# The last units of a two-layer graph kernel: bank contents entered ahead of the products, spare units divided anew, one unit normalised inside the loop, one by tiles

## Chip, cores and metric

The kernel runs on one core of one Trainium2 chip. The metric is the device time of one execution in microseconds (us); the median of three runs of the kernel before is 2025.52 us (2024.88 to 2029.13).

## What is computed

A graph with 6250 nodes of 128 channels and 100,000 edges, sorted by receiver, passes two layers. Each layer multiplies a row gathered per edge with a filter made from the edge's length, adds the products up by receiver, and ends in a dense stage per node with the input added and a normalisation:

```
x = _layernorm(x + _L0_gnn_ref(...))     # h = x @ W_lin.T; messages = h[senders] * ef
                                         # agg = segment_sum(messages, receivers)
                                         # shifted_softplus(agg @ Wm1 + bm1) @ Wm2 + bm2
x = _layernorm(x + _L1_gnn_ref(...))     # xs, xv = x @ W_up; four kinds of message
                                         # out = segment_sum(...) @ W_out
```

## The kernel before, in words

**Tiling.** The padded edges are 196 halves of 512 edges (4 chunks of 128). For each half, POOL (GpSimd) issues four indirect DMAs, one for each chunk, that fetch the senders' rows from a table in HBM into one of four slots of `sent` (`gather`, L554); before half n it waits until the messages of half n-4 are made. A few chunks come over SP and ACT by rows instead. TensorE (PE) makes the filter of a half in PSUM, VectorE (DVE) multiplies it with the gathered rows (`msg`), PE adds up the messages by receiver with a one-hot matrix (L979, `window_sums`), and DVE adds that window to `sums` (L1337, `add_window`).

**The dense stage of layer 0.** The nodes are 13 units of four tiles of 128 rows; the last unit has one tile of 106. For each unit: `first_unit` (PE, L1064: Wm1) needs the finished sums; `cap_unit` (DVE, L1470); `unit_soft_log` (ACT, L744 and L746: Exp, Ln); `max_unit` (DVE, L1477); `second_unit` (PE: four products with Wm2 L964, a bias matmul L966, and the unit's old features added by an identity matmul, L1069 in `add_features`, all into one bank); `statistics` (DVE, L1486 and L1490); `root` (ACT, L753 and L756); `normed_unit` (DVE, L1497, writes `x_sb`); `turn_new` (PE transposes, L1084); `copy_turned` (DVE, L1510); `up_unit` (PE, L1093: W_up); `copy_rows` (DVE, L1515, into `sums`); then SP stores the unit to the table of layer 1 (L683).

**The order of work** is written out by hand in each engine's program; no scheduler moves anything. Receivers are sorted, so eleven units (`early`, units 0 to 10) have their sums before the last half and pass the dense stage inside the loop over halves, each step a fixed number of halves after the unit's last one. The last two (`late`: b, a full unit, and c, the one with 106 rows) have to wait for the last half; they pass in `finish0`, together with the steps left of the eleventh unit, a (`early[-1]`): its normalisation, turn, up product and copy.

**Spare units on ACT.** ACT's program has no branch for the case that the receivers don't fit the sorted plan. It goes through all 13 units once more (`served`, pairs of Exp and Ln on whatever `unit_in` holds), in three groups around the steps of b and c: four before their Exp and Ln, three between these and `root`, six behind `root`. DVE lets them go by counting up a semaphore, and waits for the first group before it writes to the same buffers for b and c. Behind the third group stand `all_roots` (L762, L765), a load of the Silu table (L857) and layer 1's first activation (L865).

**Layer 1.** Its first gather waits until all 13 units of the table are stored (`s_table`). Filters take the chain PE L1035, ACT L865, PE L1041, ACT L872, PE L1053 and L1057 for each pair of halves. `output_unit` (PE) of a unit takes products with two weights (L1155, 16 instructions of two passes for a full unit's four tiles and two weights, 8 rows in the trace) and then `add_features` (L1069); `statistics`, `root` and `done_unit` (L1497) follow, and SP stores the rows. The last two units come after the last half here too (`finish1` on DVE).

## Time and profile before

| what | value |
|---|---|
| median of three runs | 2025.52 us |
| the profiled execution | 2020.94 us |
| its span in the trace | 2018.9 us |
| PE busy | 1646.4 us (82%), mean granted clock 0.87 of full speed |
| DVE busy | 1406.5 us (70%) |
| ACT busy | 642.7 us (32%) |
| POOL busy | 1475.4 us (73%) |
| DMA | 151.32 MB, mean 75 GB/s |

The profiled execution took 2 us more than its span (work around the span that the trace does not hold) and 4.6 us less than the median. Busy shares are means over the two layers; between the layers, from about 1009 to 1038 us in the trace, and at the end, from about 1997 us, the engines work one after the other. "The granted clock" is the share of full speed at which TensorE ran: 1.00 is 2.4 GHz and 0.50 is 1.2 GHz.

### The profile page before, as it was taken

What the parts mean: (1) busy time and instruction counts of PE and PEld (TensorE: products, weight loads), DVE (VectorE), ACT (ScalarE), POOL (GpSimd) and SP (SyncE); (2) the same over time, 40 slices, a digit from 0 to 9 for tenths busy, and PEclk for the clock granted to TensorE, in tenths of its full rate; (3) what the DMA queues carried; (4) which work ended last, traced back from release to release, by engine and by line L of the source; (5) the groups of instructions that cost most, each with busy time, mean ns of one, the idle gap of its engine ahead of it and who ended that gap; (6) DMA issues with size and microseconds to landing.
All of it is one profiled execution on the core that took longest, in us unless ns stands there. A gap on an engine that the chain in (4) does not pass through costs nothing.

```text
span 2018.9 us, 39761 instructions
## 1 busy us (share of the span) xinstructions
PE 1646.4 (82%) x10130; PEld 1225.8 (61%) x10130; DVE 1406.5 (70%) x3184; ACT 642.7 (32%) x975; POOL 1475.4 (73%) x1587
## 2 busy tenths in 40 slices
PE   4877787877788788888779878888888888998886
PEld 4665565665566666655546656666666666666565
DVE  5785655657566667666658777787777777777876
ACT  3554444444444444444341111121121122121211
POOL 5777777777777777777737777777777777777774
PEclk8788878889788878888969899899999999889988
DMA  7322223222222322222412222222222222222232
GB/s 198 105 81 81 82 81 87 81 81 81 81 81 82 84 82 81 82 81 82 117 38 58 58 60 59 59 58 58 59 59 59 59 59 58 58 60 59 59 108 44
DMA packets 105034, 151.32 MB, mean 75 GB/s; under 512 B 36700, under 2 KB 65030, under 8 KB 104702
## 3 DMA queue, kind: packets, MB, share of 16 engines
q0 software_dynamic: 49888, 101.54, 18.8%
q1 hardware_dynamic: 52528, 44.62, 7.3%
q10 hardware_dynamic: 2384, 2.54, 0.4%
q8 instruction: 87, 1.43, 0.3%
q14 instruction: 147, 1.20, 0.2%
HBM read 135.33 MB, written 13.21 MB: 74 GB/s over the span
## 4 chain that ended last, share of the span: by engine, by line
POOL 67%; issue 23%; PE 5%; DVE 3%; DMA 2%; ACT 1%; SPq 0%; DVEq 0%; ACTq 0%
POOL sent L554 67%; PE bank L964 1%; DMA sent<-up_table,senders 1%; PE bank L979 1%; DMA x_sb<-in_x 0%; PE bank L1069 0%; PE bank L1016 0%; DMA radial_embedding<-basis 0%; PE bank L1041 0%; PE bank L1035 0%; PE bank L966 0%; DMA sent<-h_table,senders 0%; DVE msg L1373 0%; PE bank L926 0%; DMA basis<-near_lengths 0%
## 5 line engine op out<-in xcount | busy, mean ns | idle before, releaser
L554 POOL DMA_INDIRECT sent<-h_table,senders x776 | 732.8, 944 | 256.8 <-issue 234.8
L554 POOL DMA_INDIRECT sent<-up_table,senders x768 | 724.7, 944 | 263.1 <-issue 231.9
L979 PE MATMUL bank<-onehot,msg 128*128 128x128 f32 x4704 | 717.6, 309 | 115.3 <-DVE msg L1408 107.1
L979 PEld LDWEIGHTS bank<-onehot,msg 128*128 128x128 f32 x4704 | 639.3, 216 | 283.2 <-DVE msg L1408 180.3
L964 PE MATMUL bank<-Wf_sb,hid 128*128 128x128 f32 x1568 | 258.3, 316 | 174.9 <-DVE msg L1373 173.4
L964 PEld LDWEIGHTS bank<-Wf_sb,hid 128*128 128x128 f32 x1568 | 227.0, 223 | 199.5 <-DVE msg L1373 196.7
L1373 DVE TENSOR_TENSOR msg<-bank,sent 128x512 f32<-128x512 f32 x196 | 135.4, 691 | 289.8 <-issue 245.9
L1324 DVE TENSOR_TENSOR onehot<-relT,bank 128x512 f32<-128x512 f32 x392 | 265.6, 677 | 11.0 <-PE bank L979 10.6
L1389 DVE TENSOR_TENSOR dots<-sent,bank 128x384 f32<-128x384 f32 x196 | 108.6, 554 | 214.3 <-DMA sent<-up_table,senders 212.0
L785 ACT ACTIVATE soft<-soft 128x512 f32<-128x512 f32 x196 | 122.7, 626 | 383.6 <-DVE soft L1344 383.6
L872 ACT ACTIVATE h<-bank,cols 128x512 f32<-128x512 f32 x98 | 67.3, 687 | 379.7 <-PE bank L1041 248.5
L865 ACT ACTIVATE h<-bank,cols 128x512 f32<-128x512 f32 x98 | 67.1, 684 | 335.5 <-PE bank L1035 219.7
L1344 DVE TENSOR_SCALAR soft<-bank,cols 128x512 f32<-128x512 f32 x196 | 145.2, 741 | 16.2 <-PE bank L1016 11.4
L1016 PE MATMUL bank<-basis,Wf_sb 50*128 50x256 f32 x784 | 143.5, 497 | 13.5 <-ACT basis L778 13.5
L1353 DVE SCALAR_TENSOR_TENSOR hid<-bank,cols,soft 128x512 f32<-128x512 f32 x196 | 145.8, 744 | 9.9 <-ACT soft L787 9.9
L1337 DVE TENSOR_TENSOR sums<-sums,bank 128x128 f32 (+1 forms) x392 | 135.2, 345 | 22.5 <-PE bank L979 14.1
L1053 PEld LDWEIGHTS bank<-w_sb,h 64*128 64x128 f32 x1568 | 98.6, 193 | 83.6 <-issue 63.0
L787 ACT ACTIVATE soft<-soft,half_const 128x512 f32<-128x512 f32 x196 | 141.4, 721 | 6.4
L1041 PE MATMUL bank<-h,w_sb 128*128 128x512 f32 x196 | 115.9, 677 | 14.7 <-ACT h L865 14.5
L1016 PEld LDWEIGHTS bank<-basis,Wf_sb 50*128 50x128 f32 x784 | 84.1, 231 | 65.1 <-issue 41.3
L1035 PE MATMUL bank<-emb_in,w_sb 16*128 16x512 f32 x196 | 112.8, 656 | 12.2 <-ACT h L872 10.0
L1053 PE MATMUL bank<-w_sb,h 64*128 64x128 f32 x1568 | 117.6, 291 | 0.0
(145 smaller groups left out, 1431.0 us busy)
## 6 DMA issues: line engine op xcount, KB each, us to landing
basis<-in_edge_weight SPq DMA_DIRECT2D x196, 100.0 KB
by_rows_sp<-h_table SPq DMA_DIRECT2D x1024, 0.5 KB
by_rows_sp<-up_table SPq DMA_DIRECT2D x1024, 0.5 KB
by_rows_act<-up_table ACTq DMA_DIRECT2D x1024, 0.5 KB
sent<-h_table,senders POOLq DMA_INDIRECT x776
sent<-up_table,senders POOLq DMA_INDIRECT x768
basis<-near_lengths SPq DMA_DIRECT2D x196, 16.0 KB
radial_embedding<-basis SPq DMA_DIRECT2D x196, 16.0 KB
```

The costliest lines, as they stand in the source:

```text
L554: pool.indirect_dma_start(sent[:, n % SLOTS, j, :], None, table, bass.IndirectOffsetOnAxis(pick, 0))\
L785: a.activation(tile_, tile_, ACT.Exp).then_inc(sm[n[0]], 1)
L787: a.activation(tile_, tile_, ACT.Ln, scale=0.5, bias=half_const[:, :])\
L964: t_.matmul(out_bank[0:rows, j, :], lhs(j), weight, start=(j == 0), stop=False, skip_group_check=True)
L979: last = t_.matmul(ps[:, k, :], msg[:, p, j, k * P:(k + 1) * P], onehot[:, p, j, :], start=(j == 0), stop=(j == HALF_CHUNKS - 1))
L1016: last = t_.matmul(filtA[q.slot][:, cs], Wf1_sb[rows, :], basis[rows, q.pair_slot, cs], start=True, stop=True, skip_group_check=True)
L1053: t_.matmul(filt1[q.slot][:, j, :], h2[rows, g, j * P:(j + 1) * P], w2_sb[rows, :], start=(j == 0), stop=False, skip_group_check=True)
L1324: v.tensor_tensor(onehot[:, p], by_chunk(relT, h).rearrange("p (j a) -> p j a", a=1) .broadcast_to([P, HALF_CHUNKS, WINDOW]), numbers[p].r ...
L1337: v.tensor_tensor(here, here, ps[:, 0:outputs, :], ALU.add).then_inc(sm["added"], 1)
L1344: v.tensor_scalar(soft[:, p, :], filtA[h.slot][:, :], bf1_c, EXP_CAP, ALU.add, ALU.min)\
L1353: v.scalar_tensor_tensor(out=hid[:, p, :], in0=filtA[h.slot][:, :], scalar=bf1_s, in1=soft[:, p, :], op0=ALU.add, op1=ALU.max)\
L1373: v.tensor_tensor(msg[:, p, :, 0:P], filtB[0], sent[:, h.slot], ALU.mult)\
```

## The change

Five things change, all by hand in the programs of PE, DVE and ACT:

1. `served` is cut after two and after five units, not after four and seven: ACT goes through two spare units before the steps of b and c, three between, eight behind.
2. `add_features` becomes `features`, which starts the accumulation in the bank instead of ending it. `second_unit` finds features and bias in the bank (`ahead_of_second`) and ends with its products. In `finish0` PE enters them for b and c before it waits for their hidden values; in the loop it waits for these first. The filter products of layer 0 keep their order.
3. In `output_unit` of layer 1 the features go first, before the wait for the last sums.
4. The eleventh unit, a, is normalised by DVE inside the loop (`early_at(h.rel - 11)` without its exception), ahead of the last two window sums; in `finish0` PE turns it before the first products of b and c, and its up product and copy come ahead of b's second products and statistics.
5. b is normalised by tiles: a new semaphore `s_tiles` counts them, and PE turns each as it comes (`turn_tiles`).

The first `finish0` below is PE's, the second DVE's.

```diff
-    served = units[:4], units[4:7], units[7:]
+    served = units[:2], units[2:5], units[5:]
...
-        def products(out_bank, n_tiles, rows, lhs, weight, which):
+        def bias_onto(out_bank, n_tiles, rows, which, start, stop):
+            return t_.matmul(out_bank[0:rows, 0:n_tiles, :], ones_bf[0:3, 0:rows],
+                             bias3[0:3, which:which + 1, :].broadcast_to([3, n_tiles, P]),
+                             start=start, stop=stop, skip_group_check=True)
+        def products(out_bank, n_tiles, rows, lhs, weight, start, stop):
...
+        def ahead_of_second(u, out_quads):
+            features(out_quads, u)
+            bias_onto(out_quads, u.tiles, u.rows, 1, False, False)
...
+        def turn_tiles(u, out_bank):
+            for t in range(u.tiles):
+                pe.wait_ge(s_tiles, t + 1)
+                last = t_.transpose(out_bank[:, t * P:t * P + u.rows], row_tile(u, t),
+                                    ident[0:u.rows, 0:u.rows])
+            last.then_inc(dense0["turned"], 1)
...
         def finish0():
             a, b, c = early[-1], late[0], late[1]
+            turn_new(dense0, a, bank[3])
             first_unit(dense0, b, bank[0])
             first_unit(dense0, c, bank[1])
-            turn_new(dense0, a, bank[3])
+            up_unit(dense0, a, quads[3])
+            ahead_of_second(b, quads[6])
+            ahead_of_second(c, quads[7])
             second_unit(dense0, b, quads[6])
             second_unit(dense0, c, quads[7])
-            up_unit(dense0, a, quads[3])
-            turn_new(dense0, b, bank[0])
+            turn_tiles(b, bank[0])
             turn_new(dense0, c, bank[1])
...
         def output_unit(sm, u, out_quads):
+            if sm is dense1_any:
+                pe.wait_ge(L1["added"], halves)
+            features(out_quads, u)
             wait(pe, L1["added"], complete[u.rel] if sm is dense1 else halves)
...
-            add_features(out_quads, u).then_inc(sm["second"], 1)
+            last.then_inc(sm["second"], 1)
...
         def finish0():
             a, b, c = early[-1], late[0], late[1]
+            copy_turned(dense0, a, bank[3])
             dve.wait_ge(dense0_any["soft_l"], len(served[0]))
             cap_unit(dense0, b, bank[0])
             cap_unit(dense0, c, bank[1])
-            normed_unit(a, quads[3])
+            copy_rows(dense0, a, quads[3])
             max_unit(dense0, b, bank[0])
             max_unit(dense0, c, bank[1])
             dve.wait_ge(dense0["hidden"], len(units))
             for u in served[1] + served[2]:
                 dve.sem_inc(dense0_any["capped"], 1)
-            copy_turned(dense0, a, bank[3])
             statistics(dense0, b, quads[6])
             statistics(dense0, c, quads[7])
-            copy_rows(dense0, a, quads[3])
-            normed_unit(b, quads[6])
+            dve.wait_ge(dense0["inverse"], b.rel + 1)
+            for t in range(b.tiles):
+                v.tensor_scalar(row_tile(b, t), quads[6][0:b.rows, t, :],
+                                mean_var[0:b.rows, b.rel, t, 0:1], inverse[0:b.rows, b.rel, t:t + 1],
+                                ALU.subtract, ALU.mult).then_inc(s_tiles, 1)
+            dve.sem_inc(dense0["normed"], 1)
             normed_unit(c, quads[7])
...
             u = early_at(h.rel - 11)
-            if u is not None and u is not early[-1]:
+            if u is not None:
                 normed_unit(u, quads[3])
```

**PE between the layers.** In the rows below bank0 and bank1 hold the first products of b and c, bank6 and bank7 their second ones, and bank3 belongs to a. Before:

```order
L979 MATMUL bank5<-onehot,msg 128x128 x4
L1064 MATMUL bank0<-sums,Wm1_sb 128x512
L1064 MATMUL bank1<-sums,Wm1_sb 128x106
L1084 MATMUL bank3<-ident,x_sb 128x128 x4
L964 MATMUL bank6<-Wm2_sb,unit_in 128x128 x4
L966 MATMUL bank6<-bias3,ones_bf 128x512
L1069 MATMUL bank6<-x_sb,ident 128x512
L964 MATMUL bank7<-Wm2_sb,unit_in 106x128
L966 MATMUL bank7<-bias3,ones_bf 106x128
L1069 MATMUL bank7<-x_sb,ident 106x128
L1093 MATMUL bank3<-W_up_sb,unit_T 128x128 x4
L1084 MATMUL bank0<-ident,x_sb 128x128 x4
```

The same place in the changed kernel (the numbers of lines are its own: L1094 is a turn, L1069 the first product, L1111 the up product, L1074 features, L962 bias, L970 products, L1102 the turn by tiles):

```order
L983 MATMUL bank5<-onehot,msg 128x128 x4
L1094 MATMUL bank3<-ident,x_sb 128x128 x4
L1069 MATMUL bank0<-sums,Wm1_sb 128x512
L1069 MATMUL bank1<-sums,Wm1_sb 128x106
L1111 MATMUL bank3<-W_up_sb,unit_T 128x128 x4
L1074 MATMUL bank6<-x_sb,ident 128x512
L962 MATMUL bank6<-bias3,ones_bf 128x512
L1074 MATMUL bank7<-x_sb,ident 106x128
L962 MATMUL bank7<-bias3,ones_bf 106x128
L970 MATMUL bank6<-Wm2_sb,unit_in 128x128 x4
L970 MATMUL bank7<-Wm2_sb,unit_in 106x128
L1102 MATMUL bank0<-ident,x_sb 128x128 x4
```

The turn of a, its up product, and features and bias of b and c now stand ahead of b's second products.

**DVE at the end of the loop and behind it.** Before (the two `sums<-sums` at the top are the last two windows):

```order
L1337 TENSOR_TENSOR sums<-sums,bank4 128x128
L1337 ISA
L1337 TENSOR_TENSOR sums<-sums,bank5 128x128
L1470 TENSOR_SCALAR unit_in<-bank0,cols 128x512
L1470 TENSOR_SCALAR unit_in<-bank1,cols 128x106
L1497 TENSOR_SCALAR x_sb<-bank3,mean_var,inverse 128x128 x4
L1477 SCALAR_TENSOR_TENSOR unit_in<-bank0,cols,unit_in 128x512
L1477 SCALAR_TENSOR_TENSOR unit_in<-bank1,cols,unit_in 128x106
L1510 COPY unit_T<-bank3 128x512
L1486 BN_STATS stats<-bank6 128x6 x4
L1490 BN_AGGR mean_var<-stats 128x2 x4
```

In the changed kernel:

```order
L1524 TENSOR_SCALAR x_sb<-bank3,mean_var,inverse 128x128 x4
L1443 TENSOR_LOAD bases
L1364 ISA
L1364 TENSOR_TENSOR sums<-sums,bank4 128x128
L1364 ISA
L1364 TENSOR_TENSOR sums<-sums,bank5 128x128
L1537 COPY unit_T<-bank3 128x512
L1497 TENSOR_SCALAR unit_in<-bank0,cols 128x512
L1497 TENSOR_SCALAR unit_in<-bank1,cols 128x106
L1542 TENSOR_SCALAR sums<-bank3 128x512
L1504 SCALAR_TENSOR_TENSOR unit_in<-bank0,cols,unit_in 128x512
L1504 SCALAR_TENSOR_TENSOR unit_in<-bank1,cols,unit_in 128x106
```

The four normalising rows of a moved ahead of the last two windows, and its two copies ahead of b's hidden values and statistics.

**PE at the end of layer 1.** bank7 is b's output, bank0 c's. Before, and then in the changed kernel:

```order
L1155 MATMUL bank7<-W_outA,sums 128x128
L1155 MATMUL bank7<-W_outB,sums 128x128
L1069 MATMUL bank7<-x_sb,ident 128x512
L1155 MATMUL bank0<-W_outA,sums 106x128
L1155 MATMUL bank0<-W_outB,sums 106x128
```

```order
L983 MATMUL bank4<-onehot,msg 128x128 x8
L983 MATMUL bank5<-onehot,msg 128x128 x8
L1074 MATMUL bank7<-x_sb,ident 128x512
L1181 MATMUL bank7<-W_outA,sums 128x128
L1181 MATMUL bank7<-W_outB,sums 128x128
```

The features of b stand between the last window's matmuls and b's products, and no longer behind these.

## Rows read from the trace of the kernel before

**Rows 1.** The page's gathers of layer 1: busy us, mean ns; idle before, of it issue.

```profile
L554 POOL DMA_INDIRECT sent<-up_table,senders x768 | 724.7, 944 | 263.1 <-issue 231.9
```

**Rows 2.** Timeline of POOL: start, us, engine, line, operation, idle before.

```profile
1008.13 0.94 POOL L554 DMA_INDIRECT sent<-h_table,senders  x1 [0.30 <-issue]
1038.16 0.94 POOL L554 DMA_INDIRECT sent<-up_table,senders  x1 [29.09 <-DMA up_table<-sums]
```

**Rows 3.** Timeline of ACT between the layers.

```profile
1011.00 0.21 ACT L756 ACTIVATE inverse<-inverse 128x4 f32<-128x4 f32 x1
1012.34 0.63 ACT L744 ACTIVATE unit_in<-unit_in 128x512 f32<-128x512 f32 x1 [1.13 <-DVEq L1626]
1020.85 0.63 ACT L744 ACTIVATE unit_in<-unit_in 128x512 f32<-128x512 f32 x1 [0.51 <-DVEq L1539]
1026.57 0.30 ACT L753 ACTIVATE inverse<-mean_var,eps 128x4 f32<-128x4 f32 x1 [1.79 <-DVE mean_var L1490]
1027.61 0.61 ACT L744 ACTIVATE unit_in<-unit_in 128x512 f32<-128x512 f32 x1
1035.70 1.28 ACT L857 ACT_TABLE_LOAD   x1
1038.14 0.69 ACT L865 ACTIVATE h<-bank,cols 128x512 f32<-128x512 f32 x1 [1.16 <-PE bank L1035]
```

**Rows 4.** Timeline of DVE between the layers.

```profile
1014.35 0.29 DVE L1337 TENSOR_TENSOR sums<-sums,bank 128x128 f32 x1 [0.67 <-PE bank L979]
1017.57 0.99 DVE L1470 TENSOR_SCALAR unit_in<-bank,cols 128x512 f32<-128x512 f32 x2 [2.93 <-ACT unit_in L746]
1018.48 1.36 DVE L1497 TENSOR_SCALAR x_sb<-bank,mean_var,inverse 128x128 f32<-128x128 f32 x4
1025.23 0.89 DVE L1486 BATCH_NORM_STATS2 stats<-bank 128x6 f32<-128x128 f32 x4 [2.81 <-PE bank L1069]
1027.88 0.69 DVE L1515 TENSOR_SCALAR sums<-bank 128x512 f32<-128x512 f32 x1 [0.74 <-PE bank L1093]
1028.48 1.68 DVE L1497 TENSOR_SCALAR x_sb<-bank,mean_var,inverse 128x128 f32<-128x128 f32 x5
1030.59 0.86 DVE L1510 COPY unit_T<-bank 128x512 f32<-128x512 f32 x2 [0.43 <-PE bank L1084]
```

**Rows 5.** Timeline of PE between the layers; the last row from inside layer 0.

```profile
1014.70 1.33 PE L1064 MATMUL bank<-sums,Wm_sb 128*128 128x512 f32 x4 [0.48 <-DVE sums L1337]
1020.58 2.08 PE L964 MATMUL bank<-Wm_sb,unit_in 128*128 128x128 f32 x8
1023.12 2.08 PE L1069 MATMUL bank<-x_sb,ident 128*128 128x512 f32 x2
1031.34 2.50 PE L1093 MATMUL bank<-W_up_sb,unit_T 128*128 128x128 f32 x10 [0.69 <-DVE unit_T L1510]
...
371.94 1.06 PE L964 MATMUL bank<-Wf_sb,hid 128*128 128x128 f32 x8
```

**Rows 6.** Stretches: from:to, length, then PE, PEld, DVE, ACT, POOL busy, granted clock.

```profile
1016.10:1019.80 3.70, 0.00 (x0) 0.00 (x0) 2.23 (x7) 2.82 (x6) 0.00 (x0) 1.00 0.00 0
1020.50:1027.00 6.50, 6.50 (x20) 4.32 (x20) 2.56 (x13) 4.23 (x8) 0.00 (x0) 0.50 0.00 0
```

**Rows 7.** Timeline of DVE and POOL at the start of layer 1.

```profile
1062.62 0.28 DVE L1408 TENSOR_TENSOR msg<-bank,dot 128x128 f32<-128x128 f32 x1
1068.15 0.94 POOL L554 DMA_INDIRECT sent<-up_table,senders  x1 [0.30 <-issue]
```

**Rows 8.** Timeline of PE and DVE at the end, and a stretch as in rows 6.

```profile
2002.82 3.26 PE L979 MATMUL bank<-onehot,msg 128*128 128x128 f32 x16 [2.27 <-DVE msg L1408]
2006.73 0.77 PE L1155 MATMUL bank<-W_outA,sums 128*128 128x128 f32 x2 [0.66 <-issue]
2011.33 0.89 DVE L1486 BATCH_NORM_STATS2 stats<-bank 128x6 f32<-128x128 f32 x4 [4.71 <-PE bank L1069]
...
2006.70:2010.00 3.30, 3.27 (x15) 3.30 (x16) 0.00 (x0) 0.00 (x0) 0.00 (x0) 0.50 0.06 10
```

33 lines of the change are left out of this document (19 added, 14 removed).

## The prediction

> **What bounds the kernel now.** I read the page first, then the timelines of single engines between the layers and at the end, then stretches with the clock. The page's row for layer 1's gathers [rows 1] shows POOL busy for 724.7 us and between gathers for 231.9 us, with one large wait left over: 29.09 us between the last gather of layer 0 and the first of layer 1 [rows 2]. POOL starts a gather every 1.25 us and inside the layers waits for almost nothing. So whatever the change does inside the loops (features and bias ahead of the products for the early units, ten of them before a) is covered by POOL, and I cost it at nothing: were POOL not the bound, it would still be the same instructions in another order. What counts is the stretch in which POOL waits, and the end, where PE works alone. Each us out of the 29.09 moves all of layer 1 forward, as long as the filters of layer 1 keep up.
>
> The stretch before, step by step: the last window is added at 1014.35 [rows 4], b's and c's first products run from 1014.70 [rows 5]; DVE could take them at about 1015.8 but stands until 1017.57 for ACT, which goes through four spare pairs from 1012.34 [rows 3, 4]. Hidden values are ready when PE starts b's second products at 1020.58; products, bias and features run at half clock (0.50, 1.2 GHz) [rows 5, 6], so statistics start at 1025.23 and root at 1026.57 [rows 3, 4]. DVE then is late by itself: it waits for a's up product, copies it at 1027.88, and normalises b only at 1028.48. The turned b is copied at 1030.59, and the first gather follows 7.57 us later.
>
> **1. Spare pairs, and a inside the loop.** Four pairs take 1012.34 to about 1017.54, 1.30 us each; two end at 1014.94. What is late next is PE. DVE now normalises a (1.36 us, the same row as at 1018.48 [rows 4]) ahead of the last two windows. Its inverse is ready at 1011.21 [rows 3], before DVE gets there at about 1012.9, so this is no wait, but it occupies DVE until 1014.3, and the two adds and their register loads follow: I put the last add 0.4 us later. PE turns a meanwhile. First products then start at 1015.1; b's two passes are some 1.0 of the 1.33 us [rows 5], so DVE caps b at 1016.15 instead of 1017.57: **1.4 us gained** (bounds 1.0 and 1.75, with a delay of the last add of 0.8 or none). From there to the second group of spare pairs (1020.85) the same instructions run in 3.28 us; a's copy (0.69 us) takes the place that a's normalising had in the wait for ACT. The second group starts at 1019.4.
>
> **2. Second products.** PE now goes from the first products to a's up product (8 passes) at 1016.4, then to features and bias of b and c, then to the products. At full clock 8 passes are 1.06 us (last row of [rows 5]), and features of 512 columns half of the 2.08 us of 1023.12, so PE is through with features and bias at 1019.0, when b's hidden values come (1019.1). Eight passes: statistics at about 1020.4, root possible at 1021.8 (1.34 us behind, as now). That is almost 5 us sooner than before, but ACT is in the second group: three pairs, 3.9 us from 1019.4. **Root comes at 1023.35, bound by ACT: 3.2 us gained** in all up to here, of which 1.6 us of PE's gain stay unused.
>
> **3. Copy of a out of the way.** From root to the usable inverse ACT takes 0.55 us; now DVE has nothing in front of it, and normalises b at 1023.9 instead of 1028.48. The gain grows to 4.5 us.
>
> **4. Tiles.** Before, 2.11 us pass from the start of normalising b to the copy of the turned b [rows 4]. With turns behind each tile, only the last turn is left behind the fourth tile, and it lies beside DVE's own row for c (1.68 less 1.36, 0.32 us): 1.72 us, 0.4 gained. The three more counts and waits are not in the trace; between nothing and 0.1 us each, since PE gets a tile only every 0.34 us and has time for them. The gain is **4.9 us**.
>
> **5. Up products and stores** of b and c are unchanged: 7.57 us. The ten passes at 1031.34 took 2.50 us, at half clock; I leave them so, since PE is nearly idle before them in both kernels. At full clock they would be 1.2 us less, the low end. First gather at 1033.3.
>
> **6. Can layer 1 follow?** ACT has eight spare units behind root now. Root to third group is 1.04 us, third group to table load 8.09 us [rows 3], two pairs more 2.6 us: table load at 1035.1, first Silu at 1036.4 at the latest, instead of 1038.14. So the filter chain moves by only 1.7 us where the gathers move by 4.9. The cover: the gather at 1068.15 is the first of half 6 and needs the messages of half 2, which ended at 1062.90 [rows 7], 5.25 us of slack; 3.2 are used, 2 left. The later halves have more. Cost nothing.
>
> **7. The end.** The last window's matmuls end at 2006.08, products start at 2006.73, statistics at 2011.33 [rows 8]. Features now run in the gap, but as PE runs in order and the clock is at 0.50 there (features up to 2.08 us), they don't fit into 0.65 us: the same work starts 0.65 us sooner, without a hole. Gain between 0.3 (if the clock comes back at the same moment as before) and 0.65; I take **0.6**.
>
> **Sum:** 4.9 + 0.6 = 5.5 us. The profiled execution would go from 2020.94 to 2015.4 (span 2013.4), and the median, which lay 4.6 above it, from 2025.5 to **2020.0**. That is 0.27%; a measurement of this kernel can tell about 0.2% (4 us) from no change.
>
> **Rival A: the array is slow at the new place.** The 1.06 us of step 2 rests on the full clock, and no row shows PE in this order. Before, the clock was still 1.00 through the idle 1016.1 to 1019.8 and fell to 0.50 when the products had begun [rows 6]; with that hole filled I expect it to stay up until b's products are done. Against that: the stretch from 1012.9 on has short holes. If it is at 1.2 GHz, features and bias of b and c take 3.5 us (2.08, 0.6, and 0.8 for c) and the products 2.08, so that root comes at 1024.5, and with a's up product slow as well at 1025.5: 1.1 to 2.1 us back. Time 2021.1 to 2022.1. The Trainium skill, "TensorE: Matmul & The Clock Gate", Part 4, states that PE transposes do not count as busy for the clock. By that rule the turn of a leaves a hole in what keeps the clock up, and this rival is what it would make of the change; no row here separates turns from products. Chance 0.15.
>
> **Rival B: the transition gains, the end takes some back, and nothing can be told.** The last window and b's outputs took 3.26 and 4.58 us at mixed clock [rows 8]. From 8 passes at 1.06 or 2.08 us they would be some 2.0 and 3.0 at full clock, 3.8 and 5.5 at half: 2.9 less or 1.5 more than now. The state there hangs on what PE did before, and this moves. With the worse end the gain is 4.0, and with a last add that is 0.4 later still 3.6: 2021.9, within 0.2%. Chance 0.17, with every smaller miss of steps 1 to 4.
>
> **Rival C, slower: the filter chain takes POOL's place.** ACT's two added pairs stand right ahead of layer 1's first Silu. Beyond the 5.25 us of slack each us that the chain is later than now is lost on all gathers from half 6 on. It decides from a first Silu at 1043.4 (1038.14 + 5.25); were root not earlier at all, the two pairs would put it at 1039.5, still covered. To be slower by over 0.2% it would have to come at about 1048: with 4 us lost and the end's 0.6 kept, 2029.6. For it speaks that PE runs this chain at half clock and that ACT is late already by my own sum; against it the 7 us between. Chance 0.03. That the change doesn't do what it says is excluded by the order of instructions shown above.
>
> **How the numbers follow.** The forecast has 0.65: 5.5 us, from 4.05 up to 8.4 (up products at full clock, or a good end: 5.5 + 2.9). Rival A is partly above 4.05 us of gain (0.08) and partly below (0.07). Faster by over 0.2%: 0.65 + 0.08 = 0.73. Within 0.2%: 0.07 + 0.17 = 0.24, less 0.01 for a small loss; slower 0.04 with rival C. The range goes from 2025.5 - 8.3 = 2017.2 to rival A's bad case with a bad end, 2023.2.
>
> **What would show it.** Right: POOL's wait between the layers is 24 us, not 29; ACT goes through its second group into root without a pause; b's normalising starts within 1 us of root; granted clock 1.00 until b's second products are done; no wait of POOL for messages in layer 1; first Silu about 2 us earlier while PE waits for ACT before it; at the end no hole between the last window and features. Wrong: b's second products at 2.08 us (rival A); an idle of POOL on messages at half 6 (rival C); root released by DVE's moments and not by ACT's own queue; last window added later than 1015.

## The result, and the profile after

The changed kernel takes 2021.08 us (median of 9 runs, 2019.1 to 2023.35), the kernel before 2026.31 us (9 runs, 2024.88 to 2029.13). The ratio is 0.9972 with a 95% interval of 0.9963 to 0.9981: by the ratio 5.7 us less, between 3.8 and 7.5 (the two medians differ by 5.2). So the kernel is faster, by about 0.28% (0.19% to 0.37%).

The profiled execution of the changed kernel took 2020.73 us, its span 2018.3, against 2020.94 and 2018.9 before. So the two traces differ by only 0.6 us where the runs differ by 5.7: the traced execution of before was 4.6 us quicker than its median, and that of the changed kernel is at its own. The first lesson is in that: here two spans can't be subtracted, while stretches between the same two events can be compared. The page of the changed kernel, busy time by engine and then the gathers of layer 1, which answer to [rows 1]:

```profile
PE 1661.7 (82%) x10130; PEld 1237.7 (61%) x10130; DVE 1400.7 (69%) x3184; ACT 643.0 (32%) x975; POOL 1479.0 (73%) x1587
...
L554 POOL DMA_INDIRECT sent<-up_table,senders x768 | 726.4, 946 | 260.4 <-issue 231.9
```

The timeline of the changed kernel on POOL, then ACT, DVE and PE between the layers (start, us, engine, line, operation, idle before and what ended it):

```profile
1010.38 0.95 POOL L554 DMA_INDIRECT sent<-h_table,senders  x1 [0.30 <-issue]
1037.63 0.95 POOL L554 DMA_INDIRECT sent<-up_table,senders  x1 [26.31 <-DMA up_table<-sums]
...
1014.92 0.63 ACT L744 ACTIVATE unit_in<-unit_in 128x512 f32<-128x512 f32 x1 [4.04 <-DVEq L1657]
1026.92 0.72 ACT L746 ACTIVATE unit_in<-unit_in,half_const 128x512 f32<-128x512 f32 x1
1027.55 0.28 ACT L753 ACTIVATE inverse<-mean_var,eps 128x4 f32<-128x4 f32 x1
1039.82 0.69 ACT L865 ACTIVATE h<-bank,cols 128x512 f32<-128x512 f32 x1
...
1014.64 0.69 DVE L1400 TENSOR_TENSOR msg<-bank,sent 128x512 f32<-128x512 f32 x1 [3.76 <-issue]
1017.86 0.29 DVE L1364 TENSOR_TENSOR sums<-sums,bank 128x128 f32 x1 [0.85 <-PE bank L983]
1020.39 0.99 DVE L1497 TENSOR_SCALAR unit_in<-bank,cols 128x512 f32<-128x512 f32 x2 [1.09 <-PE bank L1069]
1024.88 0.89 DVE L1513 BATCH_NORM_STATS2 stats<-bank 128x6 f32<-128x128 f32 x4 [1.26 <-PE bank L970]
1028.10 1.36 DVE L1572 TENSOR_SCALAR x_sb<-bank,mean_var,inverse 128x128 f32<-128x128 f32 x4 [1.51 <-ACT inverse L756]
1030.03 0.87 DVE L1537 COPY unit_T<-bank 128x512 f32<-128x512 f32 x2 [0.25 <-PE bank L1102]
...
1015.67 2.05 PE L983 MATMUL bank<-onehot,msg 128*128 128x128 f32 x8 [3.52 <-DVE sums L1364]
1018.37 2.31 PE L1069 MATMUL bank<-sums,Wm_sb 128*128 128x512 f32 x4
1023.69 1.38 PE L970 MATMUL bank<-Wm_sb,unit_in 128*128 128x128 f32 x10
1030.78 2.50 PE L1111 MATMUL bank<-W_up_sb,unit_T 128*128 128x128 f32 x10 [0.50 <-DVE unit_T L1537]
```

POOL's wait is 26.31 us, not 29.09 [rows 2] and not the 24 I had written. ACT goes out of its second group (1026.92) into root (1027.55) without a pause, and b is normalised 0.55 us later. But the last window, the row at 1015.67, and b's first products take 2.05 and 2.31 us, half-clock prices (the first products took 1.33 before [rows 5]); the page's busy time of PE is 1661.7 us and was 1646.4, and that of DVE hardly moved. The stretches of the changed kernel, columns as in [rows 6], show where the clock went:

```profile
1012.20:1014.40 2.20, 0.00 (x0) 0.00 (x0) 0.00 (x0) 0.00 (x0) 0.00 (x0) 1.00 0.32 30
1014.50:1021.40 6.90, 5.73 (x21) 4.70 (x22) 4.33 (x11) 2.81 (x5) 0.00 (x0) 0.51 0.01 2
1021.50:1025.10 3.60, 3.56 (x21) 2.17 (x19) 1.80 (x4) 2.95 (x7) 0.00 (x0) 1.00 0.24 73
```

All engines wait for the last gathered rows, PE until 1015.67; the granted clock is 1.00 in the first part of that wait, about half (0.51 in the row) from about 1014.6 to 1021.4, and back at 1.00 for the second products (1.38 us; 2.08 before).

The end of the changed kernel, PE and then DVE:

```profile
2004.42 3.68 PE L983 MATMUL bank<-onehot,msg 128*128 128x128 f32 x16 [3.48 <-DVE msg L1435]
2007.94 1.02 PE L1074 MATMUL bank<-x_sb,ident 128*128 128x512 f32 x2
...
2010.80 0.89 DVE L1513 BATCH_NORM_STATS2 stats<-bank 128x6 f32<-128x128 f32 x4 [2.14 <-PE bank L1181]
```

From the end of the last window (2008.10) to b's statistics 2.70 us pass; before it was 5.25 (2006.08 to 2011.33 [rows 8]). The features row costs 1.02 us, the price at full clock: the clock had fallen at about 2004.45 and was back at 2007.86, before PE came to the place of the old hole.

**The accounts of the two traces.** The moment at which every trace can be laid on the others is z, the start of DVE's last message of layer 0 (L1400 above, 1014.64; before 1012.06). z comes 2.58 us later, 2.25 of it because POOL's last gather comes later (1010.38, not 1008.13 [rows 2]); from z to the first gather of layer 1 it is 22.99 us instead of 26.10, 3.11 less; the 768 gathers of layer 1 span 1.73 more, and the last landing 0.4; from the last rows to the end it is 16.45 instead of 18.65, 2.2 less. 2.58 - 3.11 + 1.73 + 0.4 - 2.2 = -0.6. POOL's pace (946 ns a gather instead of 944) hides most of the gain of 5.3 in these two traces. It goes with the execution and not with the kernel: the same program run again (e1) spans 957.67 us over layer 1's gathers, the kernel before again (e5) 959.60.

### The profile page after: what moved, and what is told of

It reads as the page before. It is cut to its first block, busy times and chain, and to the rows that moved or that the text cites. A ratio compares the mean times of both kernels' runs of the same rounds, so it can differ in the third digit from the quotient of the medians.

```text
span 2018.3 us, 39762 instructions
## 1 busy us (share of the span) xinstructions
PE 1661.7 (82%) x10130; PEld 1237.7 (61%) x10130; DVE 1400.7 (69%) x3184; ACT 643.0 (32%) x975; POOL 1479.0 (73%) x1587
## 4 chain that ended last, share of the span: by engine, by line
POOL 69%; issue 23%; PE 3%; DMA 2%; DVE 2%; ACT 0%; SPq 0%; DVEq 0%; POOLq 0%; ACTq 0%
POOL sent L554 69%; DMA sent<-up_table,senders 1%; PE bank L970 0%; PE bank L983 0%; DMA x_sb<-in_x 0%; PE bank L926 0%; DMA radial_embedding<-basis 0%; DMA basis<-near_lengths 0%; PE bank L918 0%; DVE dot L1426 0%; PE bank L1020 0%; PE bank L1074 0%; DVE msg L1421 0%; DVE onehot L1351 0%; PE bank L1111 0%
## 5 line engine op out<-in xcount | busy, mean ns | idle before, releaser
L983 PE MATMUL bank<-onehot,msg 128*128 128x128 f32 x4704 | 729.1, 313 | 103.5 <-DVE msg L1435 95.9
L983 PEld LDWEIGHTS bank<-onehot,msg 128*128 128x128 f32 x4704 | 648.1, 218 | 270.1 <-DVE msg L1435 162.2
L970 PE MATMUL bank<-Wf_sb,hid 128*128 128x128 f32 x1568 | 258.9, 317 | 173.5 <-DVE msg L1400 171.8
L970 PEld LDWEIGHTS bank<-Wf_sb,hid 128*128 128x128 f32 x1568 | 228.7, 224 | 197.4 <-DVE msg L1400 194.5
L1400 DVE TENSOR_TENSOR msg<-bank,sent 128x512 f32<-128x512 f32 x196 | 135.3, 691 | 289.9 <-issue 241.4
L1046 PE MATMUL bank<-h,w_sb 128*128 128x512 f32 x196 | 123.4, 716 | 16.3 <-ACT h L865 16.1
```

What stands on the lines that cost most here:

```text
L970: last = t_.matmul(out_bank[0:rows, j, :], lhs(j), weight, start=start and j == 0, stop=stop and j == n_tiles - 1, skip_group_check=True)
L983: last = t_.matmul(ps[:, k, :], msg[:, p, j, k * P:(k + 1) * P], onehot[:, p, j, :], start=(j == 0), stop=(j == HALF_CHUNKS - 1))
L1046: t_.matmul(bank[0][:, :], w1_sb[:], h1[:, g, :], start=True, stop=True)\
L1400: v.tensor_tensor(msg[:, p, :, 0:P], filtB[0], sent[:, h.slot], ALU.mult)\
```

## The experiments

Theory 1 was my own sum with the clock named: the transition is shorter by some 4.7 us, and what the changed trace lacks of it is one execution's clock. Theory 2 (the rival): the slow array belongs to the change. Later runs asked where the end's gain comes from, what a and the early features are worth, and what is left. The runs were timed in three groups (e1 to e4; e5 to e8; e9 to e12), the second on another chip than the other two, each beside runs of the kernel before, which took 2021.52, 2024.21 and 2021.59 us. Medians can be compared within a group, ratios with care between them. Each run has one trace, and most parts of the change are worth less than the intervals of the ratios are wide, so what a part is worth is read from stretches of the traces and not from the times. Durations below are in us from z; those of the end are from the start of the last half's first product with the gathered rows (DVE, `dots`).

| run | b capped | root | b normalised | first gather | last window of layer 1 takes | window's end to statistics | to the end | ratio to before, 95% |
|---|---|---|---|---|---|---|---|---|
| before | 5.51 | 14.51 | 16.42 | 26.10 | 3.26 | 5.25 | 18.65 | |
| before again (e5) | 5.52 | 14.15 | 15.12 | 23.91 | 2.78 | 5.75 | 18.58 | 0.9998 (0.9989 to 1.0007) |
| changed | 5.75 | 12.91 | 13.46 | 22.99 | 3.68 | 2.70 | 16.45 | 0.9972 (0.9963 to 0.9981) |
| e1 again | 4.14 | 11.26 | 11.81 | 21.35 | 3.78 | 3.67 | 17.55 | 0.9980 (0.9971 to 0.9989) |
| e2 served 4, 3, 6 | 5.52 | 12.63 | 13.19 | 22.71 | 3.67 | 2.70 | 16.49 | 0.9982 (0.9973 to 0.9991) |
| e3 a in finish0 | 5.65 | 14.42 | 15.27 | 24.30 | 3.79 | 3.62 | 17.48 | 0.9983 (0.9974 to 0.9993) |
| e4 features behind hidden | 5.14 | 12.26 | 12.81 | 22.16 | 3.78 | 2.83 | 16.74 | 0.9982 (0.9973 to 0.9991) |
| e6 features last in layer 1 | 4.15 | 11.26 | 11.82 | 21.32 | 3.78 | 5.80 | 19.62 | 0.9990 (0.9981 to 0.9999) |
| e7 entered before last window | 4.15 | 11.26 | 11.82 | 21.34 | 3.41 | 2.70 | 16.19 | 0.9970 (0.9959 to 0.9982) |
| e8 whole unit turned | 5.24 | 12.36 | 12.91 | 23.07 | 2.05 | 2.70 | 14.72 | 0.9978 (0.9969 to 0.9987) |
| e9 hole kept | 5.75 | 12.86 | 13.41 | 22.94 | 2.05 | 3.63 | 15.72 | 0.9986 (0.9977 to 0.9995) |
| e10 spares early | 5.08 | 10.92 | 11.48 | 21.00 | 2.64 | 3.76 | 16.49 | 0.9964 (0.9951 to 0.9978) |
| e11 both | 4.14 | 9.98 | 10.53 | 20.07 | 2.05 | 2.70 | 14.79 | 0.9957 (0.9943 to 0.9970) |
| e12 both, kept busy | 5.32 | 11.32 | 11.89 | 20.36 | 3.57 | 2.70 | 16.25 | 0.9963 (0.9950 to 0.9977) |

**e1: the changed kernel once more.** No edit.

> The changed kernel again, unchanged, as the base of this group. I measure in each profile the stretch from the start of the last layer-0 message (DVE, the multiplication that waits for the last gathered rows) to the first gather of layer 1: 26.1 us in the profile of before, 23.0 us in that of the changed kernel. Theory 1 (the prediction's sum: ACT's second group of spare pairs binds root): 23.0 us when TensorE is at half clock at the last window, about 21.3 us when it is at full clock there; the time is 5 to 6 us below before. Theory 2 (the gain came from how the two profiles happened to fall, and the transition gives only some 3 us): 3 us below before.

DVE, then POOL, and the stretch with the clock:

```profile
1012.37 0.69 DVE L1400 TENSOR_TENSOR msg<-bank,sent 128x512 f32<-128x512 f32 x1 [0.72 <-DMA sent<-h_table,senders]
1016.51 0.99 DVE L1497 TENSOR_SCALAR unit_in<-bank,cols 128x512 f32<-128x512 f32 x2 [0.54 <-PE bank L1069]
...
1033.72 0.94 POOL L554 DMA_INDIRECT sent<-up_table,senders  x1 [24.34 <-DMA up_table<-sums]
...
1012.40:1020.90 8.50, 8.08 (x48) 5.54 (x47) 6.09 (x15) 5.58 (x10) 0.00 (x0) 1.00 0.11 33
```

The clock is 1.00 for 8.5 us, and the turn of a lies in that stretch. 21.35 us, and a wait of 24.34: theory 1's number for the stretch. The time doesn't decide: by the ratio 4.0 us below before (2.2 to 5.9), between the 5 to 6 of theory 1 and the 3 of theory 2. What the first trace lacked, 1.64 us, goes with the clock: the traces whose transition is the same program fall in two groups, 22.99 and 22.94 (changed, e9) and 21.35 and 21.32 (e1, e6).

What sets the groups apart lies one half earlier. In e1 a's second products in the loop ran at half clock (2.08 us for eight passes), so a's statistics kept DVE until 0.72 us ahead of z, and PE went into the last window without a pause. In the changed trace the same products took 1.16 us; then DVE stood 3.76 us and PE 3.52, and the clock fell. The other traces are alike. With a's second products at half clock (before, before again, e1, e6, e12) PE's pause before the last window of layer 0 is 0 to 0.35 us, and the window runs at full clock. With them at full clock and nothing put into the pause (changed, e2, e3, e4, e8, e9, e10) it is 1.87 us in e2 and 3.10 to 3.52 in the others; the clock fell inside the pause or, in e3 and e8, up to half a microsecond behind it, and the window took 1.62 to 2.05 us instead of 1.13 to 1.16 (e5, e7, e11, e12). So in these traces the transition is slow where PE had been quick just before it.

**e5: the kernel before once more.** No edit.

> The kernel before once more, to see how its own stretch and end vary with the clock. Theory 1 (the hole of 3.9 us on TensorE between first and second products lets the clock fall every time): stretch from last message to first gather 25 to 26.5 us, second products at half clock (2.08 us for 8 passes), whatever the state at the last window. Rival: the half clock at the second products was chance, and the stretch is some 23 us in this run, so the change gains only 1 to 2 us there.

Its PE and POOL:

```profile
1024.50 1.92 PE L964 MATMUL bank<-Wm_sb,unit_in 128*128 128x128 f32 x8
1033.73 1.38 PE L1093 MATMUL bank<-W_up_sb,unit_T 128*128 128x128 f32 x10 [0.69 <-DVE unit_T L1510]
...
1039.67 0.95 POOL L554 DMA_INDIRECT sent<-up_table,senders  x1 [27.24 <-DMA up_table<-sums]
```

The second products are near the half-clock price again, but the up products are at full clock: 1.38 us against 2.50 [rows 5]. So before varies too, 26.10 and 23.91: theory 1's 25 to 26.5 failed and the rival's 23 was missed as well. Of the difference of 2.19 us, 0.36 is there at root, 0.94 more at b's normalising (a's up product ran at full clock, so DVE was rid of a's copy sooner), and 0.89 lies behind the copy of b. The gain of the transition is 4.8 us from the first trace of before to e1, and 2.6 from e5 to e1. The mean of the traces with an unchanged transition (changed, e1, e6, e9: 22.15) is 2.9 below the mean of before's two (25.0).

**e2: spare units cut as before.**

```diff
-    served = units[:2], units[2:5], units[5:]
+    served = units[:4], units[4:7], units[7:]
```

> The changed kernel with the spare units cut as before (four, three, six). Theory 1: two more pairs stand in front of b's and c's caps, so the stretch grows by 1.4 us and the time by 1.4 us when TensorE is at full clock; the first Silu comes some 1.2 us earlier, which nobody needs. Theory 2: at half clock the first products of b and c are ready only when four pairs are done anyway (4 x 1.28 = 5.1 us after the last message against 5.7 us), so that part gains nothing: 0.0 us.

The cap on DVE:

```profile
1019.07 0.99 DVE L1497 TENSOR_SCALAR unit_in<-bank,cols 128x512 f32<-128x512 f32 x2 [0.86 <-ACT unit_in L746]
```

It is released by ACT at z + 5.52, to a hundredth where before had it. At full clock PE allows it at 4.14 (e1): the new division is worth 1.38 us there. With half-clock first products, as in the first trace (5.75), PE is as late as ACT, and the division is worth nothing. Both theories were right, each for one state of the clock. The time doesn't tell it from e1 (0.9982 and 0.9980). ACT has two pairs fewer behind root here, and its first Silu stands at z + 22.51 against 25.18 in the changed trace, which is more than the 1.2 I expected.

**e3: a normalised and turned in finish0, as before**, with features and bias of b and c still ahead.

```diff
-            turn_new(dense0, a, bank[3])
             first_unit(dense0, b, bank[0])
             first_unit(dense0, c, bank[1])
-            up_unit(dense0, a, quads[3])
+            turn_new(dense0, a, bank[3])
...
             second_unit(dense0, c, quads[7])
+            up_unit(dense0, a, quads[3])
...
             cap_unit(dense0, c, bank[1])
-            copy_rows(dense0, a, quads[3])
+            normed_unit(a, quads[3])
...
-            if u is not None:
+            if u is not None and u is not early[-1]:
                 normed_unit(u, quads[3])
```

> The changed kernel with unit a normalised behind the loop as before, its up product behind b's and c's second products and its copy behind their statistics; features and bias stay ahead, spare units stay 2, 3, 8. Theory 1: the last windows are added 0.4 to 0.9 us earlier, but b's normalising stands behind a's copy again, which needs PE's up product; with features already in the bank the up product comes early enough that the copy is done before root's answer, so the net change is small: 0.0 to 0.5 us faster. Rival: the copy holds b as before, 1.3 us slower.

PE, and then ACT at root:

```profile
1020.90 1.11 PE L1094 MATMUL bank<-ident,x_sb 128*128 128x128 f32 x4 [2.04 <-DVE x_sb L1524]
1021.81 1.91 PE L1074 MATMUL bank<-x_sb,ident 128*128 128x512 f32 x2
...
1027.36 0.30 ACT L753 ACTIVATE inverse<-mean_var,eps 128x4 f32<-128x4 f32 x1 [1.57 <-DVE mean_var L1517]
```

Theory 1 fell. PE now stands 2.04 us for a's turn, since DVE caps b and c first; features come behind it at half clock, b's second products only at z + 11.88, and root is released by DVE's moments. 24.30 us, 1.36 later than e9, whose first products were about as slow (22.94). The rival had the size but only part of the way: most of it is root, 1.56 us later, and 0.30 is the copy; the up products, at 2.16 instead of 2.50, give some back. The time doesn't show it (0.9983 against e1's 0.9980). This is the part of the change on which the next ones rest: features ahead of the products pay only if PE reaches them.

**e4: features and bias behind hidden, in finish0 alone.**

```diff
+            wait(pe, dense0["hidden"], b.upto())
             ahead_of_second(b, quads[6])
-            ahead_of_second(c, quads[7])
             second_unit(dense0, b, quads[6])
+            wait(pe, dense0["hidden"], c.upto())
+            ahead_of_second(c, quads[7])
```

> The changed kernel with features and bias of b and c entered only after PE has waited for their hidden values (same instructions, same banks). Theory 1: statistics come 1.4 us later at full clock, and moments then just when ACT ends its second group: 0 to 0.3 us slower; at half clock 2.7 us later and root late by 1 to 2 us. Rival: root is bound by PE, 1.4 us slower at full clock too.

ACT and DVE:

```profile
1024.08 0.72 ACT L746 ACTIVATE unit_in<-unit_in,half_const 128x512 f32<-128x512 f32 x1
1024.71 0.28 ACT L753 ACTIVATE inverse<-mean_var,eps 128x4 f32<-128x4 f32 x1
...
1023.17 0.89 DVE L1515 BATCH_NORM_STATS2 stats<-bank 128x6 f32<-128x128 f32 x4 [2.39 <-PE bank L970]
```

From cap to statistics it is 5.58 us instead of 4.27 (e1: 4.14 to 8.41), 1.3 more. Root doesn't move: 7.12 us behind the cap, as in e1 (7.12; changed trace 7.16), because ACT's three spare pairs end there. So the part of the change that gave it its name is worth nothing between the layers in these traces, as long as a is out of the way, ACT has three pairs and PE is at full clock for these products; the case at half clock, for which I expected 1 to 2 us, did not come up.

**e10: one pair more is taken ahead of b.** DVE lets the first group go one half sooner, so that four pairs fit where two did, and two stay in the middle.

```diff
-    served = units[:2], units[2:5], units[5:]
+    served = units[:4], units[4:6], units[6:]
...
-            if h.rel == halves + 3:
-                for u in served[0]:
-                    dve.sem_inc(dense0_any["capped"], 1)
...
+            if h.rel == halves + 2:
+                for u in served[0]:
+                    dve.sem_inc(dense0_any["capped"], 1)
```

> The changed kernel with the spare units cut four, two, seven, and the first four let go one half earlier (with a's statistics, before DVE waits for the last gathered rows). If ACT's second group binds root, as the prediction has it and the traces show (root 0.03 us behind the last spare pair), root moves from 11.26 us after the last message to 9.8 or 10.0 us, where DVE's moments bind it, and the stretch to the first gather from 21.34 us to 19.9 us at full clock; the first Silu from 23.5 to 21 us. Time 1.4 us below the changed kernel. Rival: something else holds b (its tiles, its copy), stretch unchanged at 21.3 us.

ACT:

```profile
1010.03 0.61 ACT L744 ACTIVATE unit_in<-unit_in 128x512 f32<-128x512 f32 x1
...
1024.48 0.28 ACT L753 ACTIVATE inverse<-mean_var,eps 128x4 f32<-128x4 f32 x1
```

The first pair runs at 1010.03, 3.5 us ahead of z (1013.56), where the changed kernel had it 0.28 behind. Root comes 5.84 us behind the cap, not 7.12: one pair, 1.28 us. It still starts as soon as ACT's last pair ends (no idle in its row), so ACT binds it and not yet DVE's moments. The stretch is 21.00 us and not 19.9, since the last window was at half clock here; e11 below has 20.07 at full clock. The ratio is 0.9964, against 0.9986 for e9 in the same group, with intervals that just overlap.

**e8: b normalised and turned as a whole unit.**

```diff
-            turn_tiles(b, bank[0])
+            turn_new(dense0, b, bank[0])
...
-            for t in range(b.tiles):
-                v.tensor_scalar(row_tile(b, t), quads[6][0:b.rows, t, :],
...
+            normed_unit(b, quads[6])
```

> The changed kernel with b normalised as a whole and turned as a whole. Theory 1: from the start of b's normalising to the copy of the turned b 2.3 us instead of 1.94 us (0.4 us slower; before it was 2.11). Rival: the per-tile handshake costs what it saves, 1.94 us.

DVE:

```profile
1029.32 1.68 DVE L1524 TENSOR_SCALAR x_sb<-bank,mean_var,inverse 128x128 f32<-128x128 f32 x5 [1.70 <-ACT inverse L756]
1031.89 0.86 DVE L1537 COPY unit_T<-bank 128x512 f32<-128x512 f32 x2 [0.89 <-PE bank L1094]
```

2.57 us from normalising to the copy, where I had put 2.3, against 1.93 in the changed trace, both with turns at half clock: the tiles are worth 0.64 there. At full clock it was 2.11 before [rows 4] and is 1.79 in e4 and e12: 0.3.

**e6: layer 1's features last, as before.**

```diff
-            if sm is dense1_any:
-                pe.wait_ge(L1["added"], halves)
-            features(out_quads, u)
             wait(pe, L1["added"], complete[u.rel] if sm is dense1 else halves)
...
-            last.then_inc(sm["second"], 1)
+            t_.matmul(out_quads[0:u.rows, 0:u.tiles, :], ident[0:u.rows, 0:u.rows],
+                      x_sb[0:u.rows, u.rel * UNIT_TILES:u.rel * UNIT_TILES + u.tiles, :],
+                      start=False, stop=True, skip_group_check=True).then_inc(sm["second"], 1)
```

> The changed kernel with the features of layer 1 behind the products, as before. Theory 1 (only the 0.65 us hole is filled): from the last message's start to b's statistics 0.3 to 0.7 us longer than the 9.0 to 10.0 us of the runs with features first. Theory 2 (the hole behind the last window also puts off the return of the full clock by several us): 11 us, 1 to 2 us longer, and the granted clock comes back 3 to 4 us behind the end of the last window instead of within 1.5 us.

The traces of e1 and e6 reach the end in the same phase: both last windows take 3.78 us. Stretches of e1, then of e6, with the granted clock behind POOL's column:

```profile
1998.60:2002.40 3.80, 3.78 (x17) 3.78 (x18) 0.29 (x1) 0.00 (x0) 0.00 (x0) 0.50 0.02 4
2002.40:2004.10 1.70, 1.70 (x4) 0.67 (x3) 0.42 (x1) 0.00 (x0) 0.00 (x0) 0.50 0.00 0
2004.20:2006.20 2.00, 2.00 (x19) 2.00 (x19) 0.13 (x1) 0.00 (x0) 0.00 (x0) 0.98 0.03 8
```

```profile
1998.60:2002.30 3.70, 3.70 (x16) 3.43 (x16) 0.22 (x1) 0.00 (x0) 0.00 (x0) 0.50 0.00 0
2002.40:2007.30 4.90, 4.32 (x17) 3.91 (x18) 0.42 (x1) 0.00 (x0) 0.00 (x0) 0.50 0.01 3
2007.50:2008.10 0.60, 0.60 (x4) 0.34 (x3) 0.00 (x0) 0.00 (x0) 0.00 (x0) 0.91 0.00 0
```

With features in the hole the clock is back at about 2004.3, with the hole left open (4.32 of 4.90 us busy) at about 2007.6. Statistics stand 10.02 and 12.15 us behind the last half's first product: 2.1 us, where I had put 0.6. The times agree in direction (0.9990 against 0.9980 for e1 and, in the same group, 0.9978 for e8 and 0.9970 for e7), with intervals that overlap.

A second pair meets the end alike, with the clock falling inside the last window: e5 (features last, hole open) and e10 (features in the hole):

```profile
2006.49 2.78 PE L979 MATMUL bank<-onehot,msg 128*128 128x128 f32 x16 [2.45 <-DVE msg L1408]
...
1999.48 2.64 PE L983 MATMUL bank<-onehot,msg 128*128 128x128 f32 x16 [2.61 <-DVE msg L1435]
```

In e5 the clock fell 1.12 us into the window (2007.61) and came back 6.8 us later, in e10 1.28 us into it (2000.76) and 3.4 us later. From the last half's first product to statistics it is 11.10 and 8.97 us: 2.1 again. Over all traces with this program's end (changed, e1 to e4, e8, e10) the last stretch is 14.72 to 17.55 us, over the three with features last (before, e5, e6) 18.58 to 19.62.

**e9: features first in the bank, but behind the wait for the last sums**, so that order and hole are taken apart.

```diff
-            if sm is dense1_any:
-                pe.wait_ge(L1["added"], halves)
-            features(out_quads, u)
             wait(pe, L1["added"], complete[u.rel] if sm is dense1 else halves)
+            features(out_quads, u)
```

> The changed kernel with the features of layer 1 still first, but behind the wait for the last sums, so that TensorE's hole of 0.65 us after the last window is back and the order of the instructions is the changed one. From the end of the last window to b's statistics it took 2.7 us (full clock back soon) to 3.7 us with features in the hole, 5.3 to 5.8 us with features last (before, before again, e6). Theory 2 (the hole puts off the return of the clock): 5 us or more again in a run whose last window ends at half clock. Theory 1 (only the hole's own length): 3.3 to 4.4 us.

PE at the end:

```profile
2000.35 2.05 PE L983 MATMUL bank<-onehot,msg 128*128 128x128 f32 x16 [2.43 <-DVE msg L1433]
2003.11 1.10 PE L1074 MATMUL bank<-x_sb,ident 128*128 128x512 f32 x2 [0.70 <-DVE sums L1362]
```

In this execution the clock never fell at the end: 2.05 us for the last window. The question of the clock stayed unanswered; what it shows is the hole's price at full clock, 3.63 us to the statistics against 2.70 in e8, which was at full clock as well: 0.9.

**e7: features and bias of the last two units entered before the last window, in both layers.**

```diff
             b = h.before(5)
+            if b.rel == halves - 1:
+                ahead_of_second(late[0], quads[6])
+                ahead_of_second(late[1], quads[7])
...
             up_unit(dense0, a, quads[3])
-            ahead_of_second(b, quads[6])
-            ahead_of_second(c, quads[7])
...
+            if b.rel == halves - 1:
+                wait(pe, s_done, len(early))
+                features(output_bank(late[0]), late[0])
+                features(output_bank(late[1]), late[1])
```

> The changed kernel with features and bias of b and c (layer 0) and features of b and c (layer 1) entered before the last window's matmuls, where TensorE waits for the last gathered rows (idle 3.5 us). Theory 1: the clock stays full or the last window is less slow; in the transition features were already hidden behind ACT, so nothing but the clock is gained there (0 to 1.6 us); at the end 1 to 2 us of features leave the path: statistics at 7.5 to 8.5 us after the last dots, against 9 to 10. Together 1 to 3 us faster than the changed kernel. Rival: the features end too late and push the last window, 0 us.

The transition is the same as e1's, 21.34 us, and the end is at its short value, 2.70 us from window to statistics, no better than features in the hole: statistics at 8.68 us, not the 7.5 to 8.5 of theory 1. The time, 0.9970, can't be told from the changed kernel's. What the edit changes is what stands in the wait for the last rows. In e7 and in e11 below a's second products ran at full clock, as in the seven traces whose last window of layer 0 was slow; here PE's pause before it was 0.80 and 1.69 us, and the clock stayed at 1.00 until b's second products were done. That is two of two against none of seven. The price of the edit shows in e12.

**e11: e7 and e10 together.**

> Spare units four, two, seven and early as in e10, features and bias before the last windows as in e7. Stretch 19.9 us as in e10 (20.5 to 21 if the clock falls before the last window); end as in e7, statistics 7.4 to 8.7 us behind the last dots. Time 1.5 to 3 us below the changed kernel, ratio to before 0.996.

POOL, then PE: last window of layer 0, second products, last window of layer 1.

```profile
1033.12 0.94 POOL L554 DMA_INDIRECT sent<-up_table,senders  x1 [23.34 <-DMA up_table<-sums]
...
1014.09 1.13 PE L983 MATMUL bank<-onehot,msg 128*128 128x128 f32 x8 [1.69 <-DVE sums L1369]
1020.19 1.38 PE L970 MATMUL bank<-Wm_sb,unit_in 128*128 128x128 f32 x10 [2.00 <-DVE unit_in L1509]
1997.98 2.05 PE L983 MATMUL bank<-onehot,msg 128*128 128x128 f32 x16 [1.24 <-DVE msg L1440]
```

20.07 us to the first gather, 14.79 from the last rows to the end, both the shortest or close to it, and 2012.67 us (2012.57 to 2013.8) against 2021.59 of before in the same group: 0.9957. It beats before clearly. Against the changed kernel the quotient of the two ratios is 0.9985, from different groups and with intervals that overlap by a little (0.9963 to 0.9970); of the traces it has the shortest span, 2010.2 us.

**e12: e11 with PE kept busy ahead of the up products.** Its two added matmuls write an unused bank and are no part of the computation.

```diff
             second_unit(dense0, c, quads[7])
+            for _ in range(2):
+                t_.matmul(quads[2][:, :, :], ident[:], x_sb[:, 0:UNIT_TILES, :],
+                          start=True, stop=True, skip_group_check=True)
             turn_tiles(b, bank[0])
```

> As e11, with two more matmuls of 512 columns into a free bank behind c's second products, whose result nobody reads, to fill TensorE's wait for b's normalised tiles. Theory (the half clock in the up products costs 1.1 us and comes from that wait): up products of b and c at 1.38 us instead of 2.50, stretch 18.8 us, 1.1 us below e11. Rival: the clock falls all the same, 2.50 us and the same stretch; or the extra matmuls delay the tiles' turns, slower.

PE:

```profile
1015.59 1.16 PE L983 MATMUL bank<-onehot,msg 128*128 128x128 f32 x8
1021.47 2.04 PE L970 MATMUL bank<-Wm_sb,unit_in 128*128 128x128 f32 x10 [2.00 <-DVE unit_in L1512]
1027.57 1.38 PE L1111 MATMUL bank<-W_up_sb,unit_T 128*128 128x128 f32 x10 [0.48 <-DVE unit_T L1545]
```

The up products are at full clock, as hoped, 1.38 us and not 2.50, and from the copy of b to the first gather it is 6.68 us instead of e11's 7.61. But the stretch is 20.36 us, no better than e11 (and 0.9963 against 0.9957). The loss lies mostly ahead of the two matmuls: b is capped at 5.32 and not at 4.14. PE was late in this execution, with a's second products at half clock, so features and bias, which e7 and e11 put ahead of the last window, ran until 1015.6 and pushed it: it starts 2.45 us behind z, in e11 1.04. This is the rival of e7. The clock then fell at about 1022.0, half a microsecond after PE's wait of 2.00 us for b's hidden values, and the second products took 2.04 us instead of 1.38; of that only 0.16 reaches root, which is 6.00 us behind the cap instead of 5.84. With one trace, and the clock falling elsewhere than in e11, it isn't shown that the two matmuls brought the full clock.

## Why the prediction was right, and where it was not

The forecast was 2020.0 us, faster, from a before of 2025.5; measured were 2021.08 from 2026.31, by the ratio a gain of 5.7 where 5.5 were summed. The sum is right, but two of its terms are off in size, in opposite directions; that they partly cancel is luck. In the traces the transition gives 2.9 us on the mean and the end 1.6 (18.65 and 18.58, against 16.45 and 17.55): 4.5, which lies in the interval of 3.8 to 7.5.

- **Step 1, 1.4 us** from the spare pairs. Right at full clock: the cap at 4.14 (e1), not 5.51. Its condition was left out: the clock has to hold over the last window and first products. In the changed trace it didn't, and b was capped 0.24 us later than before. The last add, which I put 0.4 us later, is 0.93 later there, one of my own signs of being wrong, and 0.27 in e1.
- **Step 2, root bound by ACT's second group, 3.2 us in all.** Right: root follows the last pair without a pause in both traces, and stands at 11.26 us from z in e1, 3.25 less than before. The 1.6 us of PE's gain that I called unused are unused: e4 takes 1.3 of them away and root stays. What I did not see is how much of the step rests on a alone (e3).
- **Steps 3 and 4, 4.9 us.** In e1 b is normalised 4.61 us sooner, 0.55 behind root, and copied at 13.75 instead of 18.53: 4.8. The tiles, put at 0.4, are worth 0.3 with turns at full clock and 0.64 at half (e8).
- **The mis-sized terms: steps 3 and 5.** I took one trace of before as the kernel before, up products at 2.50 us included, with full clock as the low end of the changed kernel only. e5 has them at 1.38 in the kernel before. It also normalises b 0.97 us behind root where before had 1.91, so that the copy of a, from which step 3 took its 1.3 us, held b by some 0.4 there (0.97 less the changed kernel's 0.55). The 4.9 us are the gain against the slowest transition I have seen; against e5 it is 2.6, and in the changed trace it was 3.1 and 0.9. The range held it all the same, from the bounds of rival A.
- **Step 6, cost nothing.** Right. First Silu at z + 25.18 and 23.53 instead of 26.08. The slack of the gather at the start of half 6 over the messages of half 2, 5.25 us before [rows 7], is 2.11 in the changed trace and 3.20 in e1 (I wrote 2); POOL waited for no message in layer 1 by more than 0.3 us.
- **Step 7, 0.6 us at the end.** Wrong in size by a factor of nearly three. I priced the hole by its length, 0.65 us, with the clock's return held fixed, and that was the error. With it filled the clock returned 3.3 us sooner in e1 than in e6, which had fallen together, and 3.4 us behind its fall in e10 instead of 6.8 in e5. The products behind it then cost some half. The changed trace against before shows nothing of this: there the clock was back before the features began.
- **Rival A** came in half: the array was slow, at 1.2 GHz, but at the last window and the first products and not at features and second products: b's and c's ten passes took 1.38 us in every run that has them in one row and a in the loop, but for e12. In the changed trace the clock fell in the wait for rows, before a's turn had its chance; in e1 it stayed at 1.00 over the stretch that holds this turn. The Trainium skill, "TensorE: Matmul & The Clock Gate", Part 4, states that a transpose does not count as busy in the same way as a product. Of that rule the traces show only that one turn of a unit between products brought the clock down in none of the five in which it was up (e1, e6, e7, e11, e12); no run here has turns alone. **Rival B** was right that the end varies with the clock (14.72 to 17.55 us with this program's end), wrong that the new one is the worse. **Rival C** stayed away: the first Silu is at 1039.82 in the changed trace, with z 2.58 us later, where it decided from 1043.4.

What stays open: whether the hole alone brings the clock back later. e9 was to show it and met a clock that had not fallen; only the pairs e1 with e6 and e10 with e5 speak for it, in both the order of features and products differs as well, and in both the trace with the hole comes from the other chip. Open too is whether the change makes the slow transition more frequent: a's second products ran at full clock, as they did ahead of each slow last window, in nine of the twelve traces of the changed kernel and its variants and in neither of the two of before. Not tried: filling PE's wait of 2 us for hidden in e11, behind which the clock fell in e12.

## What to carry to other kernels

Where engines take turns, ask for each moved instruction which engine ends the wait behind it: the early features in layer 0 gave nothing by themselves (e4), because ACT's spare pairs ended last, and the cure was one pair moved to where ACT had nothing to do (e10, 1.28 us). Work put into an engine's wait costs nothing only if the wait is there: e12 had none, and the last window was pushed by some 1.4 us. Price a hole in TensorE's work not by its length alone but by the clock behind it, and take such a price from several traces: the same program gave transitions 1.6 us apart, the kernel before 2.2 us. When a few us in 2000 are to be found, measure stretches from an event that both kernels share, not spans.

## What the runs showed of the hardware that was not expected

- At the end a hole of 0.65 us went with a return of the full clock 3.3 us later (e6 against e1; e5 against e10 3.4), and with 2.1 us of time in both pairs. With the clock full throughout it cost 0.9 (e9 against e8).
- The slow executions of the transition are those in which PE had been quick: the last window of layer 0 ran at half clock behind pauses of PE of 1.87 to 3.52 us in seven traces, and at full clock behind 0 to 1.69 us in the other seven.
- The granted clock falls some time behind the beginning of an idle stretch, and not always inside it: in the changed trace at about 1014.6, 2.4 us into an idle of 3.52; before at about 1020.4, between the two stretches of [rows 6], when PE had idled 3.8 us and then worked for half a microsecond. Behind idle stretches of 2.00 us it went both ways: e11 kept 1.00 through the products that followed, e12 did not.
- POOL's 768 gathers of layer 1 spanned 957.6 to 957.8 us in eleven traced executions and 959.5 to 959.6 in three (changed, e5, e8), whatever the kernel: 1.9 us, as much as several parts of this change.
